# Attends issued in pairs, a ring of five exponentials, and the maximum rows at the end of the slot

**Profile.** The page is one execution under the profiler, slowest core; times in us unless marked ns, Lnnn a source line. Parts: engine busy times, 40 slices in busy tenths (PEclk is TensorE's granted clock), DMA queues, the critical chain, the costliest instruction groups (busy, mean ns, idle before and its releaser), DMA issues.

```text
span 2251.3 us, 44596 instructions
## 1 busy us (share of the span) xinstructions
PE 1986.6 (88%) x13236; PEld 1090.3 (48%) x13236; DVE 1613.3 (72%) x2275; ACT 1331.8 (59%) x2344; POOL 989.7 (44%) x1101
## 2 busy tenths in 40 slices
PE   7878999899999989998999899899999988885059
PEld 6764445444444444445445444444454445653048
DVE  5675887578668847884886578568857856598976
ACT  2224775577467737774775577467747743497820
POOL 0132664467256616662764466256726650032000
PEclk9998999999999999999999999999999998998579
DMA  7330000000000000000000000000000000033634
GB/s 282 125 125 24 13 18 7 25 19 15 17 18 15 15 25 9 16 13 25 13 18 7 25 19 16 24 10 17 14 24 13 16 9 12 17 146 135 209 110 129
DMA packets 62880, 100.65 MB, mean 45 GB/s; under 512 B 9488, under 2 KB 46224, under 8 KB 62736
## 3 DMA queue, kind: packets, MB, share of 16 engines
q1 hardware_dynamic: 50464, 80.51, 11.3%
q10 hardware_dynamic: 10864, 12.99, 1.7%
q0 software_dynamic: 1408, 5.24, 0.7%
HBM read 51.53 MB, written 31.46 MB: 37 GB/s over the span
## 4 chain that ended last, share of the span: by engine, by line
PE 68%; issue 15%; DVE 11%; ACT 5%; DVEq 0%; ACTq 0%; POOL 0%; POOLq 0%
PE ps L599 17%; PE ps L520 10%; PE ps L622 8%; PE ps L545 7%; PE ps L623 7%; PE ps L579 5%; DVE nmax L1100 4%; PE ps L725 4%; PE ps L535 3%; DVE o_norm L1126 3%; PE ps L461 2%; ACT gq L921 2%; PE ps L563 2%; PE ps L555 1%; ACT ubuf L903 1%
## 5 line engine op out<-in xcount | busy, mean ns | idle before, releaser
L850 ACT ACTIVATE probs<-ps,sc 128x320 f32<-128x320 f32 x1280 | 606.7, 526 | 295.9 <-PE ps L623 288.1
L428 POOL TENSOR_TENSOR psum_p<-psum_p,probs 128x320 f32<-128x320 f32 x768 | 692.5, 931 | 67.5 <-ACT probs L850 67.4
L1100 DVE TENSOR_REDUCE nmax<-ps 128x1 f32<-128x640 f32 x640 | 512.8, 819 | 104.4 <-PE ps L545 104.3
L428 POOL TENSOR_TENSOR psum_p<-probs 128x320 f32<-128x320 f32 x256 | 231.3, 924 | 675.1 <-ACT probs L850 443.2
L599 PE MATMUL ps<-probs,v_pair 128*64 128x320 f32 x2560 | 486.8, 459 | 10.4 <-issue 10.4
L622 PE MATMUL ps<-qA,kA 128*128 128x320 f16 x1280 | 378.1, 306 | 36.2 <-issue 22.9
L623 PE MATMUL ps<-qB,kB 65*128 65x320 f16 x1280 | 376.2, 304 | 0.0
L545 PE MATMUL ps<-kA,qA 128*128 128x320 f16 x1280 | 284.9, 304 | 14.1 <-DVE nmax L1100 14.1
L622 PEld LDWEIGHTS ps<-qA,kA 128*128 128x128 f16 x1280 | 126.4, 99 | 195.2 <-ACT probs L850 122.8
L599 PEld LDWEIGHTS ps<-probs,v_pair 128*64 128x64 f32 x2560 | 129.4, 135 | 183.6 <-issue 178.6
L545 PEld LDWEIGHTS ps<-kA,qA 128*128 128x128 f16 x1280 | 99.2, 98 | 203.6 <-issue 108.9
(11 more groups left out here) (178 smaller groups left out, 3137.6 us busy)
## 6 DMA issues: line engine op xcount, KB each, us to landing
xbuf<-x_t SPq DMA_DIRECT2D x32, 512.0 KB, 3.3
inv_all<-inv SPq DMA_DIRECT2D x384, 40.0 KB, 1.9
u_scratch<-ubuf SPq DMA_DIRECT2D x48, 320.0 KB, 2.2
uin<-u_scratch SPq DMA_DIRECT2D x30, 512.0 KB, 3.6
h_scratch<-h_all POOLq DMA_DIRECT2D x8, 640.0 KB, 3.9
h<-h_scratch SPq DMA_DIRECT2D x8, 640.0 KB, 4.4
h_scratch<-h SPq DMA_DIRECT2D x8, 640.0 KB, 3.3
hin<-h_scratch SPq DMA_DIRECT2D x10, 512.0 KB, 5.0
```

Source lines behind the costliest of these rows:

```text
L428: pool.tensor_tensor(dst, src, probs[:, (10 * par + u) % RING, h, :], ALU.add).then_inc(sum_done, 1)
L850: fn(probs[:, (10 * par + u) % RING, h, :], score[h], ACT.Exp, scale=S_SCORE).then_inc(prob_ready, 1)
L1100: v.tensor_reduce(nmax[:, i:i + 1], work[x][:, :, 0:HT], op=ALU.max, axis=AX.XY, negate=True).then_inc(work_free[x], 1)
```

**Old kernel.**

| what | value |
|---|---|
| time, median of 3 runs | 2247.99 us (2245.33 to 2253.13) |
| span of the profiled execution, which has no separate time of its own | 2251.3 us |
| busy share of the span: TensorE, VectorE, ScalarE, GpSimd | 88%, 72%, 59%, 44% |
| 1250.00 to 1500.00 us, inside the attention: TensorE, VectorE, ScalarE, GpSimd busy | 235.00, 171.43, 159.20, 135.71 us |
| granted TensorE clock in that stretch | 0.96 |
| chain that ended last: TensorE, issue, VectorE, ScalarE | 68%, 15%, 11%, 5% |

**Task.**

```python
h = tok(x, weight, weighted_sum)             # (8, 512, 256)
h = concatenate([h, txt], axis=1)            # (8, 640, 256)
h = h + attn(layernorm(h))
h = h + ffn_quantised(layernorm(h))

def attn(x):                                  # 16 heads of 64
    Q = einsum('btd,hkd->bthk', x, W_Q) + b_Q
    K = einsum('btd,hkd->bthk', x, W_K) + b_K
    V = einsum('btd,hkd->bthk', x, W_V) + b_V
    scores = einsum('bqhk,bshk->bhqs', Q, K) / sqrt(64)
    out_h = einsum('bhqs,bshk->bqhk', softmax(scores), V)
    return einsum('bqhk,hdk->bqd', out_h, W_O) + b_O
```

**Modification.** The loop over ten steps becomes a loop over five groups. A group issues the scores of two steps with other work between them, and then two attends in a row, of steps `2g-2` and `2g-1`; the last two attends of a slot fall into the first group of the next one. The sums of the slot before, and with them ScalarE's `save_output` and `copy_sums`, go one step later. The maxima go in threes per group instead of two per step: 0 in group 1, then 1 and 2 ahead of the second scores and 3 behind the attends, and so on; the last is issued behind the last scores. `max_row` and `move_rows` go from step 8 to the end of the slot, ahead of the Q projection. The ring gets a fifth buffer, and an assertion on memory moves up.

```diff
-RING = 4
+RING = 5
...
         v_pair = [place(f"v_pair{i}", [128, TT, 128], F32, a) for i in range(2)]
+        assert a[0] <= h_at
         probs = place("probs", [128, RING, 2, HT], F32, a)
         psum_p = place("psum_p", [128, 2, T], F32, a)
-        assert a[0] <= h_at
...
-                for u in range(10):
+                def scores(u):
                     half, j = divmod(u, TT)
                     for h in range(2):
                         pe.wait_ge(prob_ready, n_prob(*back(S, u, 1), h))
                         mm(score[h], kA[par][:, h, j * 128:(j + 1) * 128], qA[par][:, h, half * HT:(half + 1) * HT], start=True, stop=False)
                         mm(score[h], kB[par][0:65, h, j * 128:(j + 1) * 128], qB[par][0:65, h, half * HT:(half + 1) * HT],
                            start=False, stop=True).then_inc(score_ready, 1)
-                    if u == 0 and nxt:
+
+                for g in range(TT):
+                    scores(2 * g)
+                    if g == 0 and nxt:
                         use(n_work(b, s, "K", last=last), project(1, b + (s + 1) // 8, (s + 1) % 8))
-                    maximum_of(2 * (u - 2) - 1)
-                    if u >= 2:
-                        attend(S, par, u - 2)
-                    elif finish:
-                        attend(S - 1, other, 8 + u)
-                    if u == 1 and finish:
+                    if g == 1 and finish:
                         pe.wait_ge(sum_done, 16 * (S + 1))
                         use(n_work(b, s, "sum", last=last), sum_rows)
-                    if u == 2 and nxt:
+                    for i in ((), (), (1, 2), (4, 5), (7, 8))[g]:
+                        maximum_of(i)
+                    scores(2 * g + 1)
+                    if g == 4:
+                        maximum_of(9)
+                    for u in (2 * g - 2, 2 * g - 1):
+                        if u >= 0:
+                            attend(S, par, u)
+                        elif finish:
+                            attend(S - 1, other, 10 + u)
+                    if g == 1 and nxt:
                         pe.wait_ge(qk_ready, S + 2)
-                    maximum_of(2 * (u - 2))
-                    if u == 8 and nxt:
-                        pe.wait_ge(nmax_ready, S + 2)
-                        use(n_work(b, s, "row", last=last), max_row)
+                    if 1 <= g <= 3:
+                        maximum_of(3 * g - 3)
+                if nxt:
+                    pe.wait_ge(nmax_ready, S + 2)
+                    use(n_work(b, s, "row", last=last), max_row)
...
-                    if u == 1 and finish:
+                    if u == 2 and finish:
                         save_output(S - 1, other)
                         copy_sums(S - 1, n_work(b, s, "sum", last=last))
...
-                    if u == 8 and nxt:
-                        move_rows(n_work(b, s, "row", last=last), other)
+                if nxt:
+                    move_rows(n_work(b, s, "row", last=last), other)
```

**Forecast.** TensorE bounds the kernel before; after pairing, new waits and VectorE's 11.2 us chain from the first maximum make the slot about 21.6 us, 0.4 more, times some 62 slots 25 us: 2273 us, range 2222 to 2300.

**Effect.** Run time went up by 2.2%.

The change makes the kernel slower: 2298.47 us in the median (2294.29 to 2305.12), against 2250.56 us for the kernel before, each over four runs. The ratio is 1.0222, with a 95% interval from 1.0204 to 1.0239. It was forecast as 2273 us.

What follows compares the result with a forecast made beforehand.

Steps and rivals of the forecast that it cites:

- The saving of the pairs: TensorE's attends: a pair's second adds 0.54 us, so pairing takes off 0.23 us, five times per slot, 1.2 us.
- That TensorE would stop being the only bound: In the slot: TensorE's saving, some 73 us over 64 slots, is lost to new waits; VectorE sets the later pace.
- Where the first maximum starts: Early in the slot: 0.7 us of sums moves onto the path; first maximum starts at about 716.1, before at 714.49.
- the pieces that the forecast lists behind the earliest third scores: On TensorE, from 712.7 at the earliest: third scores, sums, fourth scores and two attends, then the first maximum at about 716.1.
- VectorE's chain from the first maximum to the row: Later slot: start, ten reductions, scaling, idle time ahead of maximum 3 and conversion take 11.2 us, to 727.3.
- its last term: End of VectorE's chain, ahead of the row: the conversion of the maxima, put at 0.25 us.
- The last step, from the slot to the time: Whole attention: the slot takes about 21.6 us, 0.4 more than before, times some 62 slots 25 us.

**Why the prediction had the direction right and the size too small.**

**The main cause.** Issuing the attends in pairs saves 0.23 us of TensorE per pair, and takes away single attends that TensorE worked on while it would otherwise have waited. In a middle slot of the attention 1.15 us of TensorE's work went, and its waits grew from 0.65 to 2.4 us. About half of the loss of 48 us comes from one instruction: VectorE's conversion of the ten maxima now stands on the path, and it lasts until a GpSimd addition that runs beside it ends, 0.622 us in the median where it had taken 0.175. With the conversion done by ScalarE the changed kernel took 2277.4 us, some 24 us less than with it on VectorE. The other half lies in TensorE's waits for exponentials and for the two work buffers.

With the pairing alone in the kernel before, the kernel took 2280.65 us, 1.48% more than before (1.20 to 1.75%): there, too, the new waits were larger than the saving. But they were not the same waits. The largest, 0.95 us per slot, ended with VectorE's copy of K, which took 1.085 us in the median against 0.489 us in the changed kernel, as it, too, lasted past the end of a GpSimd addition. So that the pairing loses time in the whole change for the same reason is argued from the sums, and not shown wait by wait.

**The saving of the pairs: right.** The forecast was that the second attend of a pair costs 0.54 us where one apart costs 0.77, 1.2 us per slot. Two attends in a row took 1.23 us from start to start in the changed kernel, and the attends' busy time fell from 486.8 to 422.2 us.

**That TensorE would stop being the only bound: right as far as the runs show.** When three of the five pairs of a slot were broken up again, TensorE had 0.7 us more to do per slot and the time rose by 12 us, where 44 us would have come if its work set the slot. Some 15 of the missing 32 us came from a shorter conversion in that run (0.343 us in the median against 0.622), so TensorE's work still counts in part.

**Where the first maximum starts: the time was right, the reason wrong.** The forecast put it 8.3 us after the slot's first scores, and it is at 8.31 us. It gave as the reason that 0.7 us of sums move behind the third scores. With the sums put back ahead of them, the first maximum came at 8.56 us and the kernel took 2311.9 us, 14 us more than the changed kernel (1.0283 against 1.0222). By the timeline ScalarE sets this stretch: it works without a break on the high parts of Q, two exponentials, the high parts of K, four more exponentials and the saved accumulator, and only behind that may the first attend start; it started 0.1 us after the saving ended, with the sums in either place. The sums fill a wait of TensorE. That the time was met is partly luck: the pieces that the forecast lists behind the earliest third scores add up, at its own prices, to a start at 8.0 us, and no piece stands for the other 0.3.

**VectorE's chain from the first maximum to the row: close in its sum, and its last term is where the size was lost.** The forecast was 11.2 us, and 11.45 us were measured in the slot shown (709.94 to 721.39). But its terms were off on both sides. The ten reductions took 7.8 us from start to start and not 8.2; the scaling among the maxima took 0.76 and not 1.22; ahead of maximum 3 VectorE idled 1.14 us and not 1.0; another 0.48 us of idle time ahead of maximum 6 had been left out; and the conversion with its hand-over, put at 0.25 us, took 0.78 us (720.61 to 721.39). The last one is the step of the forecast that failed, a term put three times too small at a place where nothing follows that could take it up. Its median over the trace was 0.622 us, against 0.175 us before; over 64 slots the sum rose from 11.2 to 36.7 us. That is 25 us, as large as what moving the conversion to ScalarE won back and as what the forecast lacked: 2273 us were forecast, and with the conversion on ScalarE 2277.4 us were measured. That these two come so close is partly luck, as the other terms were off in both directions and cancel.

The hold itself is read from the ends, and no run took GpSimd's addition away: in both traces 63 of 64 conversions end 0.03 to 0.05 us after a GpSimd addition ends. Before, the conversion began 0.14 us ahead of such an end, in nearly every slot; after the change it begins 0.3 to 0.7 us ahead of one. In the five other kernels that were run with this conversion on VectorE, its median lay between 0.27 and 0.65 us, and again 63 of 64 ended 0.03 to 0.10 us after an addition. The forecast took the duration from a trace in which the conversion happened to meet the addition's end. The Trainium skill states, on the page "SBUF — State Buffer", section "Who interferes with whom", that VectorE in a two-port mode, which `tensor_scalar` can enter if its operands meet the conditions, and GpSimd shut each other out of a shared port pair for a whole instruction, and that `tensor_reduce` never contends on trn2. The trace agrees with both: the conversions end with the additions, and the reductions, which read PSUM here, kept their mean of 819 ns. That the conversion ran in such a mode is not shown.

**The last step, from the slot to the time: too small by 0.3 us per slot.** The forecast slot was 21.6 us, 0.4 more than before, taken 62 times for 25 us; the one shown here takes 21.91 us, and the middle slots 21.87 us in the mean, 0.66 us more than before. From the first scores of the first slot to those of the last 43.7 us came in place of the 25, and with the conversion on ScalarE 19.1 us. The last slot of the program, which prepares no other and has no maxima, took 2.7 us more from its first to its last scores: 15.96 us against 13.28. About half of that goes with the clock: the granted clock was 0.89 of full speed in the mean of that slot, so for a part of it TensorE had the lower of its two levels, 1.2 GHz, and 1.00 in the kernel before; the same slot took 14.53 us at 1.00 in the changed kernel with shorter reductions. The other 1.2 us come with the pairs, in a slot where VectorE's reductions play no part.

**What the wait at the work buffers cost.** With all reductions over half of the keys the changed kernel took 2245.87 us, some 59 us less by the ratios to the kernel before (0.9961 against 1.0222), and the kernel before 2236.75 us, some 15 us less (ratio 0.9932). VectorE's pace thus matters to the paired order far more than to the single one. But it isn't all: the paired kernel still is not faster than the single one. TensorE's waits for exponentials ahead of the scores, read from start to start in the middle slots, were 1.4 us per slot with the shorter reductions, against 1.0 us with the full ones and 0.1 us in the kernel before.

**What stays open.** That ScalarE's chain is what holds TensorE in the first seven microseconds of a slot was read from the timelines and from the run with the sums moved; no run shortened ScalarE's work there. No run had the ring of five without the pairs, or kept GpSimd's additions away from VectorE's conversion or its copy of K. Whether the pairs would pay with two score banks per head was not tried.

**What to carry to other kernels.**

Before joining two pieces of work to save a switch between them, ask what each single piece was covering: here 0.7 us attends stood where TensorE would have waited for an exponential, a buffer or a copy, and joining them uncovered more than it saved. VectorE's conversion and its copy of K lasted until a GpSimd addition beside them had ended, whatever their own work; price such an instruction where it will stand, against the ends of GpSimd's instructions, and keep it off the end of a chain or give it to an engine that idles. A sum along the path should list every idle gap of the engine that sets the pace, since here one such gap was left out.

**What the runs showed of the hardware.**

The conversion of 128 x 10 numbers on VectorE took between 0.174 and 0.732 us, as GpSimd's addition beside it ended; on ScalarE it took 0.211 to 0.214 us in all 63 cases. VectorE's copy of K moved the other way: it took 0.896 us in the median beside GpSimd's additions, and 0.489 us in the changed kernel, where GpSimd waits for the later sums; each copy that began beside an addition ended 0.35 to 0.36 us after it. The fp32 attend with 64 columns cost 0.69 us to the next start when another kind of matmul followed, and its second in a row 0.54 us.
